# A vision tower on one core, redesigned in blocks of two batches with channels on partitions, a rotated basis, one phase of attention and one of experts

### What does this kernel compute?

```python
def reference(x, cls_tok, ...):
    h = _L0_tok_ref(x, W)          # patches of 16 steps, rfft, @ W.T: (4, 1024, 64)
    h = concatenate([cls_tok, h])
    h = h + attn(_layernorm(h))
    h = h + ffn(_layernorm(h))

def attn(x):
    xx = x shifted by one token
    k = exp(clip(mix(x, xx, k) @ Wk, -60, 30)); v = mix(x, xx, v) @ Wv; r = mix(x, xx, r) @ Wr
    wkv = einsum('tu,buc->btc', W, k * v)      # W: lower triangle of time weights
    return (sigmoid(r) * wkv / cumsum(k)) @ Wo

def ffn(x):
    topk_w, topk_idx = softmax of the 2 largest of x @ gate_w + gate_b
    h = relu(einsum('bsh,ehf->bsef', x, w1) + b1)
    y = x + sum over the 2 experts of topk_w * (h @ w2 + b2)
    return layernorm(y) * gamma + beta
```

### Which lines change?

A block is now half a batch of tokens of two batches at once: 64 channels of the one on partitions 0 to 63, of the other on 64 to 127, 512 tokens along the free dimension, four blocks in all. An orthogonal rotation is folded into the weights, so that channel 0 holds the mean; leaving it out centers a token, and the variance comes from a product of the squares with a small matrix. The attention of all four blocks comes first, then 64 steps of experts (4 blocks, 16 experts). A step multiplies the block with its gates before the experts (a positive gate passes through the relu), uses four products of 64 by 64 in and four out, and the outputs of all experts add up in two PSUM banks. VectorE has no gated products to add up afterwards, and GpSimd none either. The biases b1, b2 and beta enter through extra rows and products; the gates, their standard deviation and the like are spread by transfers through DRAM as before. The last layer norm of a block stands between expert steps of the next (BETWEEN).

In FILL, E is the embedding, V1 and BC the first norm, KV, R, KT and W the attention, AT its output, S2, LG, LT, G and GT norm and gates, C the class token, X the gate's multiplication, I and O the experts in and out, T and U the last norm.

```diff
--- before.py
+++ after.py
...
+BANK_E, BANK_Y, PAIR_A, PAIR_R, PAIR_Z = 6, 4, 0, 4, 6
+
+FILL = (
+    ("E", 0), ("P", 0), ("C", "x"), ("E", 1), ("V1", 0), ("C", "kv"), ("BC", 0), ("GR", 0), ("C", "c0"), ("KV", 0),
+    ("C", "att"), ("R", 0), ("V1", 1), ("KT", 0), ("BC", 1), ("E", 2), ("W", 0), ("KV", 1), ("R", 1), ("AT", 0),
+    ("KT", 1), ("S2", 0), ("C", "norm"), ("LG", 0), ("E", 3), ("W", 1), ("LT", 0), ("WR", 0), ("AT", 1), ("S2", 1),
+    ("G", 0), ("GT", 0), ("W2", 0), ("C", "turn"), ("V1", 2), ("LG", 1), ("C", "z"), ("LT", 1), ("BC", 2),
+    ("C", "gates"), ("G", 1), ("GT", 1), ("V1", 3), ("KV", 2), ("C", "spread"), ("R", 2), ("BC", 3), ("C", "y"),
+    ("KT", 2), ("KV", 3), ("W", 2), ("R", 3), ("AT", 2), ("KT", 3), ("S2", 2), ("LG", 2), ("W", 3), ("LT", 2),
+    ("AT", 3), ("S2", 3), ("G", 2), ("LG", 3), ("GT", 2), ("LT", 3), ("G", 3), ("GT", 3),
+    ("X", 0), ("X", 1), ("I", 0), ("X", 2),
+)
+
...
+BETWEEN = {
+    14: (("X2", 0),), 15: (("Y", 0),), 16: (("T", 0),), 17: (("U", 0),), 20: (("C", "out"),), 30: (("X2", 1),),
+    31: (("Y", 1),), 32: (("T", 1),), 33: (("U", 1),), 46: (("X2", 2),), 47: (("Y", 2),),
+    48: (("T", 2),), 49: (("U", 2),), 62: (("X2", 3),), 63: (("Y", 3), ("T", 3), ("U", 3)),
+}
+
+TWO_FROM = 0
+
+
+def order():
+
+    yield from FILL
+    for n in range(NS):
+        if n + 1 < NS:
+            yield ("I", n + 1)
+        if n + 3 < NS:
+            yield ("X", n + 3)
+        if n % NE == 0:
+            yield ("B2", n // NE)
+        yield ("O", n)
+        yield from BETWEEN.get(n, ())
+
...
+            def embed(k):
+                c, b0, bank = k % 2, 2 * (k // 2), BANK_E + k % 2
...
+                    for j in range(8):
+                        s = j % 2
+                        n_end = n1 - 1 if s == 1 and n1 == 16 else n1
+                        for g in range(2):
+                            mm(ps[D * g:D * g + D, bank, UV * n0:UV * n_end], wf[:, j, :],
+                               xt(b0 + g)[:, n0 + s:n_end + s, j // 2, UV * c:UV * c + UV],
+                               start=j == 0, stop=j == 7 and n1 < 16, skip_group_check=True)
...
+            def wkv(k):
+                c = k % 2
...
+                n_src = NT * (c + 1)
+                for j in range(n_src):
+                    late = max(0, P * j - UT * c)
+                    ahead = UT * c + late - P * j
+                    for g in range(2):
+                        last = mm(ps[D * g:D * g + D, bank_of(k), late:UT], kvs[:, k - c + j // NT, j % NT, g, :],
+                                  G[:, ahead:ahead + UT - late], start=j == 0, stop=j == n_src - 1,
+                                  skip_group_check=True)
+                last.then_inc(w_ps, 1)
...
+            def expert_in(n):
+                e, pair = n % NE, z_pair(n)
...
+                for f in range(2):
+                    cols = slice(D * f, D * f + D)
+                    for g in range(2):
+                        rows = slice(D * g, D * g + D)
+                        last = mm(ps[cols, pair + g, :], w1r[rows, e, cols], xg[rows, n % 3, :], start=True, stop=True)
+                last.then_inc(z_ps, 1)
+
...
+            def expert_out(n):
+                e = n % NE
...
+                for f in range(2):
+                    rows = slice(D * f, D * f + D)
+                    for g in range(2):
+                        last = mm(ps[D * g:D * g + D, BANK_Y + f, :], w2r[rows, e, :], hr[rows, n % 2, g, :],
+                                  start=e == 0 and f == 1, stop=e == NE - 1, skip_group_check=True)
+                last.then_inc(o_ps, 1)
...
-            def expert_in(u, c, p):
-                for k in range(2):
-                    e, n = 2 * p + k, 16 * u + 2 * p + k
-                    rows = slice(D * k, D * k + D)
-                    pe.wait_ge(relu_done, n + 1)
-                    mm(zb[:, k, :], w1raw[rows, e, :], xs[rows, c, :], start=True, stop=True).then_inc(z_ps, 1)
-
-            def expert_out(u, c, p):
-                n = NPAIR * u + p
-                pe.wait_ge(relu_done, 2 * n + 4)
-                pe.wait_ge(gated, n + 1)
-                for k in range(2):
-                    last = mm(yb[D * k:D * k + D, p % 2, :], w2s[:, 2 * p + k, :], hr[:, 2 * (p % 2) + k, :],
-                              start=True, stop=True)
-                last.then_inc(h_used, 1)
...
+            def relu(n):
+                pair = z_pair(n)
...
+                fn(hr[:, n % 2, :, :], ps[:, pair:pair + 2, :], ACT.Relu).then_inc(relu_ok, 1)
+
...
-            def gate(u, c, p):
-
-                n = NPAIR * u + p
...
-                    dve.wait_ge(prod_used, (NPAIR - 2) * u + p)
-                dst = acc[:, c, :] if p == 0 else prod[:, p % 2, :]
-                stt(dst, yb[:, p % 2, :], b2c[:, p:p + 1], gbs[:, c, p, :], ALU.add, ALU.mult).then_inc(gated, 1)
-                if p == NPAIR - 1:
-
-                    dve.wait_ge(gated, n + 3)
-                    dve.wait_ge(prod_used, (NPAIR - 2) * u + NPAIR)
-                    tt(acc[:, c, :], acc[:, c, :], prod[:, p % 2, :], ALU.add).then_inc(acc_done, 1)
...
+            def scan(k):
...
+                before = k0[:, 0:1] if k % 2 == 0 else sk[:, 0, UT - 1:UT]
+                dve.tensor_tensor_scan(sk[:, k % 2, :], ones[:, :], ps[:, bank_of(k), :], before, ALU.mult,
+                                       ALU.add).then_inc(sk_ok, 1)
+                dve.wait_ge(sk_ok, k + 1)
+                dve.wait_ge(er_ok, k + 1)
+                stt(er[:, k % 2, :], er[:, k % 2, :], 1.0, sk[:, k % 2, :], ALU.add, ALU.mult).then_inc(q_ok, 1)
+                dve.wait_ge(q_ok, k + 1)
+                dve.reciprocal(er[:, k % 2, :], er[:, k % 2, :]).then_inc(rq_ok, 1)
...
+            def gate(n):
...
+                tt(xg[:, n % 3, :], h[:, k, :], gbs[:, k % 2, e, :], ALU.mult).then_inc(xg_ok, 1)
+
+            def keep(k):
+                tt(x2, h[:, k, :], gbs[:, k % 2, NE, :], ALU.mult).then_inc(x2_ok, 1)
+
+            def add_up(k):
+                dve.wait_ge(o_ps, NE * k + NE)
+                dve.wait_ge(x2_ok, k + 1)
+                tt(y[:, k % 2, :], ps[:, BANK_Y, :], x2, ALU.add).then_inc(y1_ok, 1)
+                dve.wait_ge(y1_ok, k + 1)
+                tt(y[:, k % 2, :], ps[:, BANK_Y + 1, :], y[:, k % 2, :], ALU.add).then_inc(y_ok, 1)
+
...
-            def add_pair(u, c, p):
-                n = NPAIR * u + p
-                pool.wait_ge(gated, n + 3)
-                pool.wait_ge(prod_used, (NPAIR - 2) * u + p + 1)
-                pool.tensor_tensor(acc[:, c, :], acc[:, c, :], prod[:, p % 2, :], ALU.add).then_inc(prod_used, 1)
...
```

More of the change, by code:

```diff
@@ L81, in sb @@
             return ctx.enter_context(nc.sbuf_tensor(name, shape, dt))
-        def psum(name, shape, dt=F32):
-            return ctx.enter_context(nc.psum_tensor(name, shape, dt))
         def sem(name):
             return ctx.enter_context(nc.semaphore(name))
+        gate_rows = [nc.dram_tensor(f"gate_rows{k}", (ROWS,), F32, kind="Internal").ap() for k in range(NK)]
         cst = sb("cst", [P, C_END])
@@ L212, in build @@
[L212 to L226, removed]
+        ps = ctx.enter_context(nc.psum_tensor("ps", [P, 8, UT], F32))
@@ L227, in build @@
+        stored = [sem(f"stored{c}") for c in range(2)]
+        lnc = {n: sem(f"lnc_{n}") for n in ("sum", "center", "square", "sumsq", "var", "rstd", "out")}
+        c_xT, c_xx, c_rot, c_kv, c_clip, c_exp, c_kv0, c_C0, c_C0sb, c_q, c_rw, c_att, c_h1, c_x2T, c_x2sb, c_lg = [
+            sem("cls_" + n) for n in ("xT", "xx", "rot", "kv", "clip", "exp", "kv0", "C0", "C0sb", "q", "rw", "att",
+                                      "h1", "x2T", "x2sb", "lg")]
         c_gate, c_gexp, c_g, c_gT, c_gTsb, c_z, c_zb, c_h, c_moe, c_y, c_fin, c_fo, c_out = [
@@ L333, in store @@
-            def store(u, b, c):
-                sp.wait_ge(fo_done, u + 2)
-                dst = out[b, 1 + c * UT:1 + (c + 1) * UT, :].rearrange("(i p) d -> p i d", p=P)
-                sp.dma_start(dst, fo[:, :, :]).then_inc(stored, 16)
+                    src = x[b].rearrange("c (m h q) v -> h c m (q v)", h=2, q=4)[half][:, m0:m1, :]
+                    dst = xt(b)[D * half:D * half + D, m0:m1, :, :].rearrange("p m q v -> p m (q v)")
+                    sp.dma_start(dst, src).then_inc(done, 16)
@@ L354, in _ @@
-            for u in range(NU - 4, NU):
-                if u + 1 < NU:
-                    spread_gates(u + 1, (u + 1) % 2)
-                store(u, u // 2, u % 2)
+            sp.dma_start(w2raw[:, :, :], w2).then_inc(l_w2, 16)
+            sp.wait_ge(b2_ok, 4)
+            sp.wait_ge(zero_ok, 5)
+            for g in range(2):
+                for i in range(NT):
+                    rows = slice(D * g + NE * i, D * g + NE * i + NE)
+                    sp.dma_start(b2_bd[rows, i, g, :], b2r[:, 0, :]).then_inc(l_b2, 16)
@@ L358, in _ @@
+            sp.wait_ge(b1_ok, 1)
+            sp.wait_ge(w1_ok, 4)
+            for g in range(2):
```

(227 more changed lines are left out.)

994 lines of the change are left out of this document (458 added, 536 removed), and 17 rows, old and new, of tables (FILL, WINDOW).

### What does the profiler show before the change?

The page is one execution under the profiler, slowest core; times in us unless marked ns, Lnnn a source line. Parts: engine busy times, 40 slices in busy tenths (PEclk is TensorE's granted clock), DMA queues, the critical chain, the costliest instruction groups (busy, mean ns, idle before and its releaser), DMA issues.

```text
span 316.3 us, 4573 instructions
## 1 busy us (share of the span) xinstructions
PE 270.6 (86%) x1303; PEld 124.4 (39%) x1303; DVE 211.1 (67%) x594; ACT 126.7 (40%) x247; POOL 94.6 (30%) x99
## 2 busy tenths in 40 slices
PE   3185697899999999899999998999999999976860
PEld 3133474645434434443444344434443353321220
DVE  0044473743778788877788878777887787683743
ACT  1003102250663276407632764076426733634330
POOL 0000102100461156115611650155126502721451
PEclk9996579589999999999999999999999999999995
DMA  8960000959100997091009961910092019108400
GB/s 182 204 265 2 0 1 0 195 97 227 21 1 4 200 218 133 17 232 38 0 4 218 213 116 31 223 32 0 7 232 48 0 45 220 24 6 187 96 1 17
DMA packets 22629, 29.68 MB, mean 94 GB/s; under 512 B 5080, under 2 KB 13784, under 8 KB 22488
## 3 DMA queue, kind: packets, MB, share of 16 engines
q1 hardware_dynamic: 22616, 29.53, 44.1%
HBM read 28.21 MB, written 1.31 MB: 93 GB/s over the span
## 4 chain that ended last, share of the span: by engine, by line
PE 61%; DVE 17%; DMA 10%; issue 4%; ACT 3%; POOL 1%; SPq 1%; POOLq 0%; DVEq 0%; ACTq 0%
PE zb L464 19%; PE yb L471 16%; PE A L382 9%; DMA xt<-in_x 5%; DMA gbs<-router_weights 5%; PE B L434 5%; DVE prod L776 4%; PE B L452 2%; DVE gsm L755 2%; PE A L371 2%; PE A L394 1%; PE B L371 1%; PE B L444 1%; DVE acc L781 1%; PE yb L521 1%
## 5 line engine op out<-in xcount | busy, mean ns | idle before, releaser
L607 ACT ACTIVATE hr<-zb,par 128x512 f32<-128x512 f32 x128 | 80.6, 681 | 76.8 <-PE zb L464 76.4
L921 POOL TENSOR_TENSOR acc<-acc,prod 128x512 f32<-128x512 f32 x48 | 62.0, 1292 | 85.1 <-DVE prod L776 83.7
L464 PE MATMUL zb<-xs,w1raw 64*128 64x512 f32 x256 | 85.0, 649 | 1.2 <-ACT hr L607 0.8
L471 PE MATMUL yb<-hr,w2s 128*64 128x512 f32 x256 | 71.6, 613 | 3.2 <-ACT hr L607 1.8
L301 POOL TENSOR_TENSOR st<-st,mhalf 128x4 f32<-128x4 f32 x24 | 24.5, 1019 | 109.3 <-DVE st L297 108.7
L776 DVE SCALAR_TENSOR_TENSOR prod<-yb,par,gbs 128x512 f32<-128x512 f32 x56 | 41.7, 747 | 16.4 <-PE yb L471 10.4
L464 PEld LDWEIGHTS zb<-xs,w1raw 64*128 64x128 f32 x256 | 26.9, 186 | 37.8 <-ACT hr L607 25.3
L382 PE MATMUL A<-xt,wf 128*128 128x512 f32 x64 | 32.1, 647 | 7.9 <-DMA xt<-in_x 7.9
L471 PEld LDWEIGHTS yb<-hr,w2s 128*64 128x64 f32 x256 | 16.3, 135 | 41.0 <-issue 24.3
L382 PEld LDWEIGHTS A<-xt,wf 128*128 128x128 f32 x64 | 12.5, 205 | 25.7 <-issue 25.7
L434 PE MATMUL B<-G,kv 128*64 128x256 f32 x128 | 20.3, 401 | 0.0
(11 more groups left out here) (169 smaller groups left out, 317.3 us busy)
## 6 DMA issues: line engine op xcount, KB each, us to landing
gbs<-router_weights SPq DMA_DIRECT2D x32, 512.0 KB, 7.8
xt<-in_x SPq DMA_DIRECT2D x8, 1024.0 KB, 11.4
w1raw<-in_w SPq DMA_DIRECT2D x1, 1024.0 KB, 14.4
out_tokens<-fo SPq DMA_DIRECT2D x8, 128.0 KB, 6.6
cst<-in_consts SPq DMA_DIRECT2D x1, 608.0 KB, 4.5
grev<-in_time_row SPq DMA_DIRECT2D x1, 512.5 KB, 12.5
w2s<-in_w SPq DMA_DIRECT2D x1, 512.0 KB, 14.9
par<-in_small SPq DMA_DIRECT2D x1, 317.5 KB, 14.6
```

The lines of the kernel that those rows point to most:

```text
L464: mm(zb[:, k, :], w1raw[rows, e, :], xs[rows, c, :], start=True, stop=True).then_inc(z_ps, 1)
L471: last = mm(yb[D * k:D * k + D, p % 2, :], w2s[:, 2 * p + k, :], hr[:, 2 * (p % 2) + k, :], start=True, stop=True)
L607: fn(hr[:, 2 * (p % 2) + k, :], zb[:, k, :], ACT.Relu, bias=b1T[:, 2 * p + k:2 * p + k + 1]).then_inc(relu_done, 1)
L921: pool.tensor_tensor(acc[:, c, :], acc[:, c, :], prod[:, p % 2, :], ALU.add).then_inc(prod_used, 1)
```

### How fast was the old version?

| what | before |
| --- | --- |
| median of 3 runs | 319.82 us (316.87 to 321.35) |
| profiled execution, its time | 318.13 us |
| profiled execution, its span | 316.3 us |
| TensorE matmul (PE) busy | 270.6 us, 86% |
| VectorE (DVE) busy | 211.1 us, 67% |
| ScalarE (ACT) busy | 126.7 us, 40% |
| GpSimd (POOL) busy | 94.6 us, 30% |
| mean granted TensorE clock | 0.945 of full speed |
| share of PE in the chain that ended last | 61% |

### What was predicted before the run?

The prediction took TensorE to bound the kernel where the change acts, and VectorE to set the phase ahead of the experts. It summed 120 for that phase, 128 expert steps, 12 bias products and norms, 8 last norm and store: 268 us, range 244 to 304.

### Faster or slower?

The kernel now needs 0.96% more time.

The kernel after takes 322.53 us (median of 19 runs, 319.5 to 326.11) against 319.82 us before. The ratio is 1.0096, 95% interval 1.0065 to 1.0126: about 1% slower, where 268 us were forecast. The profiled execution took 324.87 us, its span is 322.7; single executions of one kernel differ by some us and this is one of the slower ones, 2.3 us above the median, so that spans and phases of different runs are to be compared to 2 or 3 us only.

A forecast was written before the change was run, and what follows sets the result against it.

The forecast's parts named there:

- 120 were forecast: Phase ahead of the experts, with attention of all blocks: 90 us behind some 30 us, so experts begin at 120 us.
- 140.3 for 148: From the first expert product to the end: 148 us forecast, from 128 steps, 12 bias products and norms, 8 last norm and store.
- VectorE sets that phase: Attention ahead of the experts: VectorE sets the pace, 19 us for a block of twice the tokens.
- 90 us behind 30 of loading and first embeddings: Ahead of the experts: four blocks, class token and setup 90 us, behind some 30 us, the first 20 the loads'.
- a reduced clock as in the fill of before: Attention ahead of the experts: gaps and reduced clock, as in the earlier fill (17.8 us busy in 25, clock 0.68).
- Four products of 64 by 64: Expert steps: the streamed columns stay the same if four such products run side by side as two do now.
- 1.06 or a little less: Expert steps: each of two groups takes 1.06 us or a little less, a step 1.9 to 2.1 us.
- a forecast of 128: Expert phase: 64 steps take 122 to 134 us, entered in the sum as 128.
- a forecast of 20: Between and behind expert steps: bias products and last norms about 12 us, last norm and store 8 us.
- The strongest case on the other side: Expert steps: four products run only two at a time, 109 us more, about 375 us; chance of slower overall 0.14.

### Why was the prediction wrong?

The forecast was 268 us with a range of 244 to 304; measured were 322.53 us, and before 319.82.

**The main cause.** The redesign makes TensorE's work smaller, but the phase of attention that stands ahead of all experts took 182.4 us, where 120 were forecast. TensorE is busy there for 127.7 us at a mean clock of 0.78, and idle for 54.7; as at full clock its work would be some 99 us, and some 29 are lost to the clock. Two kernels show both parts of the loss: three changes of order, which take away 13 us of TensorE's idle time in that phase (54.7 to 41.3), bring the kernel from 322.5 to 308.6 us; products whose results nobody reads, which only keep TensorE busy in its waits and so raise the clock of the phase to 0.92, bring it to 307.2 us. With both the kernel takes 294.0 us, 7.5% less than before (ratio 0.9248, 0.9161 to 0.9335). Its phase ahead then ends at 150.9 us, while the rest of the span stays at 140.4. The excess over the forecast lies in the first phase; the rest came out 7.7 us below it (140.3 for 148).

**The step that failed: "VectorE sets that phase", 90 us behind 30 of loading and first embeddings.** The prediction had VectorE set the pace of the phase ahead of the experts: four blocks at 19 us, the class token and the setup in 90 us, behind 30 for the loads and the first embeddings. VectorE's own work was sized well, 73.4 us in 182.4, but it does not set the pace: with its four reciprocals replaced by a 0.69 us operation it had 11.6 us less to do, and the kernel took 318.9 us, 3.6 less. TensorE and its waits do. It is busy for 127.7 us there, and its own work in that phase was not summed at all: each block needs the embedding (6.9 us at full clock, 8.6 to 9.3 us here for the second to fourth block), the products of the attention, and the products of two columns that now stand for reductions. The steps stand in one order for all engines, and an engine that waits holds up all that it has behind in its list: the waits for the gates alone were 14.1 us of TensorE. The part with the loads and first embeddings was sized too short as well: the second block's embedding ended at 48.6 us, for the forecast 30, which leaves 133.8 for the forecast 90.

**The clock, named and not priced.** The prediction spoke of gaps and of a reduced clock as in the fill of before, and put no number on either. TensorE's busy time times what its clock lacked of 1, summed over windows of 6 us of the whole span, is 31.5 us in the kernel after and 10.1 in the kernel before. The chip grants 1.2 or 2.4 GHz, here 0.50 or 1.00 in windows that lie within one level. The Trainium skill (TensorE: Matmul & The Clock Gate, "What's actually happening") says that TensorE's default is throttled and that activity lifts the throttle; the kernel with products in the waits agrees, with 0.92 instead of 0.78 in the phase ahead.

**The expert phase: right in its mechanism, near in its sum by errors of both signs.** Four products of 64 by 64 do run side by side: eight records of 0.6 us each fit into 1.04 us. A group starts 0.86 us after the last, where "1.06 or a little less" was forecast, so that 64 steps of 1.71 us are 110 us for a forecast of 128; what stands between the steps and behind them took some 31 us for a forecast of 20. Together that is 140.3 us for 148. That the shapes bring the shorter groups was shown by putting back products of 64 rows by 128 columns in and 128 rows by 64 columns out: groups at 1.01 and 1.06 us, and 344.2 us in all, 21.6 more. The Trainium skill (TensorEngine Tiling (Array Packing), "Key Properties") says that a change of the tiling mode drains TensorE; the 0.18 us a group between the two kernels agree with that. Two groups of the old shape that follow each other at half the clock took 3.79 us, two of the new shape 3.69, which agrees as well; no run tells a drain from another cost of the change. The strongest case on the other side, products that run only two at a time and 375 us, did not come.

**The lost overlap, a theory that fell.** After the result, the split into two phases looked like the cause: work that TensorE had done for the attention between the expert products now stood alone. With the attention of blocks 2 and 3 back between expert steps, the experts began 48.2 us earlier and took 45.9 us longer, and the kernel took 319.9 us. TensorE was idle there for 10.2 of 75.8 us, at a clock of 0.89. Overlap alone, in this order, does not bring the time back. Of the 45.9 us, 36.6 are more busy time of TensorE, some 8 of them by the lower clock, and 9.3 are more idle time. What stays open is how much a better interleaving would bring, and what part of the busy time goes to changes of shape.

**What lies between 294 and the forecast 268.** In the kernel that has both remedies, the phase ahead is 150.9 us, 30.9 more than the 120 forecast, and the rest of its span 7.6 less than forecast. Of the 150.9 us, some 103 are TensorE's own work (127.1 busy less 24.0), which the forecast had not summed. 24.0 are the products that nobody reads, for the most part in time that would else be waits (TensorE's idle time in the phase is 17.5 us less than with the changed order alone), and 16.3 are waits for the first loads. That the 30.9 us come in the main from TensorE's own work is worked out from these sums and not shown by a run that takes work away. The other 2.7 us are what the measured time is longer than the traced span.

### What carries over to other kernels?

Before work is gathered into a phase of its own, sum that phase for each engine, in particular for the one that bounded the kernel, and price its work at the clock of the nearest stretch with the same gaps; a fill in the trace of before gives a first figure for both (there a clock of 0.68, and TensorE busy for 17.8 of 25 us; the phase here had 0.78, and 127.7 of 182.4). Where all engines follow one list, look at the longest waits of the bounding engine and at what stands behind them in the list: an order that lets three waits go was worth 13.9 us here, about as much as the clock. Products that follow one another in one shape of tile come closer together (0.86 us a group against 1.04), so it paid here to give two products that alternate the same shape.

### What did the runs show of the hardware that was not expected?

Products that nobody reads made the kernel faster, by 15.4 us in one order and by 14.7 in another (308.6 to 294.0), though they added 33.7 and 24.0 us to TensorE's busy time.

A TensorE that is busy without a break in the records can stay at half its clock. Windows of the kernel after, at the class token's products of one column (32 records in 6.99 us):

```profile
120.00:126.00 6.00, 6.00 (x29) 6.00 (x29) 2.85 (x30) 0.21 (x1) 1.64 (x1) 0.50 0.61 150
```

It is busy for 6.00 of 6.00 us at 0.50. In the run with idle products in the waits they took 6.99 us too, again at a clock of 0.50.

A relu of 1024 columns over two PSUM banks took 1.02 us, where two of 512 took 0.68 each. A power on GpSimd took 1.64 to 1.93 us for 128x8 elements in the kernel after and 1.02 for 128x4 in the kernel before, and stands in each norm's chain; the profile's times of GpSimd are rough.
